# Two quantised attentions reordered: early second products, later rounding, some ACT work on VectorE

**Trace summary.** One profiled execution on the slowest core, in us unless ns is written; L12 is line 12 of the kernel. 1 busy time (PEld: TensorE's weight loads), 2 busy tenths in 40 slices (PEclk: granted clock), 3 DMA queues, 4 the chain that ended last, 5 costly groups with the idle time before them and its releaser, 6 DMA issues.

```text
span 264.6 us, 5600 instructions; the slowest of 8 cores (261.7 to 264.6 us)
## 1 busy us (share of the span) xinstructions
PE 236.6 (89%) x1959; PEld 191.2 (72%) x1959; DVE 174.3 (66%) x441; ACT 158.5 (60%) x444; POOL 29.9 (11%) x70
## 2 busy tenths in 40 slices
PE   7998999989999999974986997999988898989895
PEld 4766678759999999752664866789866555769674
DVE  2556789656989988668678984333564655698620
ACT  2293379835678887549836994525380293479632
POOL 0020200033001000012014430100100100100010
PEclk9999999999999999997798998899999999999999
DMA  6999999987689999999100000000000000000000
GB/s 134 270 241 250 363 323 330 305 258 241 240 238 255 319 298 274 322 307 322 61 2 1 2 2 0 0 2 0 1 2 1 0 2 0 2 0 2 5 0 17
DMA packets 23163, 35.70 MB, mean 135 GB/s; under 512 B 1976, under 2 KB 19584, under 8 KB 22512
## 3 DMA queue, kind: packets, MB, share of 16 engines
q1 hardware_dynamic: 22720, 35.02, 44.7%
q10 hardware_dynamic: 416, 0.33, 0.5%
HBM read 35.23 MB, written 0.11 MB: 134 GB/s over the span
## 4 chain that ended last, share of the span: by engine, by line
PE 51%; issue 21%; DVE 14%; POOL 6%; ACT 5%; DMA 2%; ACTq 0%; POOLq 0%; DVEq 0%
PE ring L696 8%; PE attn_out L893 7%; PE ring L882 5%; PE turned L782 4%; PE attn_out L840 4%; PE ring L873 3%; PE attn_out L857 3%; PE ring L763 3%; PE ring L703 2%; ACT P L1021 2%; PE attn_out L818 2%; PE ring L710 2%; DVE P_turned L1380 2%; DMA attn_w<-in_L_xattn_sa_wk_dram 2%; PE ring L755 2%
## 5 line engine op out<-in xcount | busy, mean ns | idle before, releaser
L1021 ACT ACTIVATE P<-ring,negm 112x112 f32<-112x112 f32 (+1 forms) x80 | 34.7, 447 | 19.3 <-DVE negm L1353 18.8
L782 PEld LDWEIGHTS turned<-ident,P 112*125 112x125 f32 (+1 forms) x208 | 29.4, 178 | 13.6 <-DVE P_turned L1380 5.0
L782 PE MATMUL turned<-ident,P 112*125 112x112 f32 (+1 forms) x208 | 35.7, 287 | 2.0 <-DVE P_turned L1380 1.6
L1353 DVE TENSOR_REDUCE negm<-ring 112x1 f32<-112x375 f32 (+1 forms) x44 | 24.3, 560 | 7.6 <-PE ring L763 4.7
L1380 DVE TENSOR_TENSOR P_turned<-turned,P_turned 125x336 f16<-125x336 f32 (+1 forms) x44 | 23.3, 531 | 4.8 <-ACT P_turned L1042 4.3
L1129 POOL TENSOR_TENSOR nrm<-mv,neghalf 112x1 f32<-112x1 f32 x11 | 6.4, 579 | 172.2 <-DVE mv L1206 172.2
L1042 ACT ACTIVATE P_turned<-turned 125x336 f16<-125x336 f32 (+1 forms) x44 | 20.8, 476 | 1.3 <-PE turned L782 1.2
L1021 ACT ACTIVATE P<-ring,negm,dmul 112x112 f32<-112x112 f32 (+1 forms) x32 | 17.6, 562 | 6.3 <-POOL negm L1137 6.3
L755 PE MATMUL ring<-keys_context_plain,keys_self 128*112 128x375 f16 x96 | 20.0, 328 | 0.3 <-DVE keys_self L1299 0.2
L1063 ACT ACTIVATE hid<-ring 128x448 f16<-128x448 f32 x16 | 8.7, 544 | 13.5 <-PE ring L882 8.9
L818 PEld LDWEIGHTS attn_out<-values_context,P_turned 125*128 125x128 f16 (+1 forms) x336 | 15.5, 98 | 1.8 <-DVE P_turned L1380 1.0
(11 more groups left out here) (214 smaller groups left out, 543.0 us busy)
## 6 DMA issues: line engine op xcount, KB each, us to landing
late_w<-in_L_xattn_e_w_dram SPq DMA_DIRECT2D x12, 1024.0 KB, 14.3
ff_w<-in_L_xattn_e_w_dram SPq DMA_DIRECT2D x2, 1024.0 KB, 17.6
attn_w<-in_L_xattn_e_w_dram SPq DMA_DIRECT2D x2, 1024.0 KB, 11.0
late_w<-in_L_xattn_wkv_dram SPq DMA_DIRECT2D x1, 2048.0 KB, 14.6
ff_w<-in_L_xattn_ff_w_dram SPq DMA_DIRECT2D x1, 2048.0 KB, 14.5
rows<-in_rows_dram SPq DMA_DIRECT2D x1, 1232.0 KB, 16.3
ff_w<-in_L_xattn_ff_w_dram SPq DMA_DIRECT2D x1, 1024.0 KB, 18.4
attn_w<-in_L_xattn_wq_dram SPq DMA_DIRECT2D x1, 1024.0 KB, 15.4
```

The costliest lines, as they stand in the source:

```text
L782: last = pe.transpose(TP[j % 2][0:w, i * T:(i + 1) * T], P[0:T, j % NP, i * w:(i + 1) * w], ident[0:T, 0:T])
L1021: last = act.activation(P[0:T, j % NP, cs], frm[0:T, cs], ACT.Exp, bias=negm[:, j % 4, i:i + 1], scale=scale, accum_out=sums[:, parity(L), ...
L1353: dve.tensor_reduce(negm[:, j % 4, 0:L.per], src, AX.X, ALU.max, negate=True).then_inc(s["max_done"], 1)
```

**Old kernel.**

| | us |
|---|---|
| median of 3 runs | 268.02 |
| profiled execution | 266.39 |
| its span, slowest core | 264.6 |
| PE busy | 236.6 (89%) |
| DVE busy | 174.3 (66%) |
| ACT busy | 158.5 (60%) |
| POOL busy | 29.9 (11%) |

**Reference program.**

```python
def _fq(x, delta, zp, n_bits):
    xi = _round_ste(x / delta) + zp
    xq = jnp.clip(xi, 0.0, 2.0 ** n_bits - 1.0)
    return (xq - zp) * delta

def _attn(x, ctx, wq, wk, wv, wo, bo, dq, dk, dv, dw):
    q, k, v = heads(x @ wq), heads(ctx @ wk), heads(ctx @ wv)
    sim = jnp.einsum('bhid,bhjd->bhij', _fq(q, dq, 128.0, 8), _fq(k, dk, 128.0, 8)) * SCALE
    attn = jax.nn.softmax(sim, axis=-1)
    out = jnp.einsum('bhij,bhjd->bhid', _fq(attn, dw, 0.0, 8), _fq(v, dv, 128.0, 8))
    return out.transpose(0, 2, 1, 3).reshape(b, n, D) @ wo + bo
h1 = _ln(x, ln1_g, ln1_b)
x = _attn(h1, h1, ...) + x          # L1A1
h2 = _ln(x, ln2_g, ln2_b)
x = _attn(h2, context, ...) + x     # L1A2
```

**Change tried.** In L1A1 both halves' products (k0 q0 k1 q1) are issued first. The second keys are rounded (kr1) ahead of the first maximum and masked (km1), all eight heads on VectorE, after the second; the second queries are rounded (qr1) after that. The values are rounded on VectorE, later, and no longer on ScalarE. In L1A2 the second queries' product stands behind the first's, their rounding in pass 1, and the mask of heads 4 to 7 in pass 2 instead of 1. Turns 9, 11 and 13 are scaled by VectorE instead of ScalarE. The nine constant matmuls ahead of the loop become two, and the two ahead of each turn's transposes become one from turn 12. The first half of the output projection (wh) moves two passes later, behind the last turn's transposes.

```diff
+SCALED_BY_DVE = [9, 11, 13]
-    "quant": "k0 q0 v s0 mx0 s1 mx1 ve ex0 k1 q1 rc0 ex1 s2 mx2 sp0 rc1 s3 mx3 tp0 ex2 sp1 te0 | ex3 rc2 tp1 av0 sp2 te1 |"
+    "quant": "k0 q0 k1 q1 kr1 s0 mx0 s1 mx1 v km1 qr1 ex0 rc0 ex1 s2 mx2 sp0 s3 mx3 rc1 ve tp0 ex2 sp1 te0 | ex3 rc2 tp1 av0 sp2 te1 |"
              " rc3 tp2 av1 sp3 te2 fin0 | tp3 av2 bits te3 tro0 | seed av3 |",
...
-        out += [("q", L, 0), ("qm", L, 0, 0)]
+        out += [("q", L, 0)] + ([("q", L, 1)] if L.quant else []) + [("qm", L, 0, 0)]
         if L in OPEN or L is L1A2:
-            out.append(("beat", L, {L0CA: 6, L1A2: 9}.get(L, 5)))
-        later = ({1: [("qm", L, 0, 1), ("q", L, 1)], 4: [("qm", L, 1, 0)], 6: [("qm", L, 1, 1)]} if L.quant else
+            out.append(("beat", L, {L0CA: 6, L1A2: 2}.get(L, 5)))
+        later = ({1: [("qr", L, 1)], 2: [("qm", L, 0, 1)], 4: [("qm", L, 1, 0)], 6: [("qm", L, 1, 1)]} if L.quant else
...
-            if n == (L.slots - 3 if L in (L0CA, L3CA) else half + 3):
+            if n == L.slots - 3:
                 out.append(("wh", L))
...
-                by = ("dve", "act") if not st[1].cross else ("act",)
+                by = ("dve", "act") if not st[1].cross else ("dve",) if st[2] in SCALED_BY_DVE else ("act",)
...
-                            for i in range(LOOP_BEATS if L is L1A2 else 1):
+                            for i in range(LOOP_BEATS if L is L1A2 and n < 12 else 1):
                                 pe.matmul(TP[j % 2][0:T, 0:4 * T], ident16[0:T, 0:T], causal16[:], start=True, stop=True)
...
-                    elif kind in ("ve", "kce") and L.quant:
+                    elif kind == "ve" and L.quant:
+                        pass
+                    elif kind == "kce" and L.quant:
...
+                    elif kind == "k" and L.quant and key not in plan.raw_mask:
+                        pass
...
+                    elif kind in ("q", "k") and L.quant and a[0] == 1:
+                        pass
+                    elif kind == "km":
+
+                        key = ("k", L.name) + a
+                        dve.scalar_tensor_tensor(kSI[:, a[0] * HT:(a[0] + 1) * HT, :],
+                                                 raw[:, raw_slot(key), 0:T].unsqueeze(1).to_broadcast([128, HT, T]), MAGIC,
+                                                 masks.unsqueeze(2).to_broadcast([128, HT, T]), ALU.subtract, ALU.mult
+                                                 ).then_inc(s["int_done"], 1)
+                    elif kind in ("q", "k", "qr", "kr", "ve", "kcq") and L.quant:
...
-                        for i in range(2):
+                        for i in range(1 if L.cross else 2):
                             cs = slice(i * L.keys, (i + 1) * L.keys)
                             last = dve.tensor_scalar(P[0:T, j % NP, cs], P[0:T, j % NP, cs], rq[:, j % 4, i:i + 1], MAGIC,
                                                      ALU.mult, ALU.add)
```

More of the change, by code:

```diff
@@ L313, in __init__ @@
         self.context_int = self.order(lambda k, L: k == "vcq")
-        self.raw_mask = self.order(lambda k, L: k == "k" and bool(L.quant))
+        self.raw_mask = {("k", L1A1.name, 0): 0}
         self.masked_q = self.order(lambda k, L: k == "qm")
@@ L580, in wait_raw @@
             eng.wait_ge(s["int_done"], plan.int[key] - 1)
-            done = sum(before[0] == "k" and v < plan.int[key] - 1 for before, v in plan.int.items())
-            if done:
-                eng.wait_ge(s["int_act"], done)
+            if any(before in plan.raw_mask and v < plan.int[key] - 1 for before, v in plan.int.items()):
+                eng.wait_ge(s["int_act"], 1)
         def quant_source(st):
@@ L740, in _ @@
                                 pe.wait_ge(s["int_done"], plan.int["k", L.name, mt] + 1)
-                                pe.wait_ge(s["int_act"], plan.raw_mask["k", L.name, mt] + 1)
+                                if mt == 0:
+                                    pe.wait_ge(s["int_act"], 1)
                             else:
@@ L1252, in _ @@
                         dve.tensor_scalar(vCI[:, c, :], raw_values[:, c], MAGIC, None, ALU.subtract).then_inc(s["context_int"], 1)
-                    elif kind in ("q", "k", "ve", "kcq") and L.quant:
-                        ringkey, p, n, which = quant_source(st)
+                    elif kind in ("q", "k") and L.quant and a[0] == 1:
[7 more added lines that the diff above has]
+                    elif kind in ("q", "k", "qr", "kr", "ve", "kcq") and L.quant:
+                        second = kind in ("qr", "kr")
+                        kind = kind[0] if second else kind
+                        key = (kind, L.name) + a
+                        ringkey, p, n, which = quant_source((kind, L) + a)
                         r = raw[0:p, raw_slot(key), 0:n]
-                        if kind in ("q", "k"):
+                        if kind in ("q", "k", "ve"):
                             wait_full(dve, ringkey)
@@ L1266, in _ @@
                         dve.wait_ge(s["clipped"], plan.int[key] + 1)
-                        if kind == "q" and L.cross:
+                        if kind == "q" and L.cross or kind == "k" and second:
                             continue
```

**Outcome.** The edit saved 0.83% of the run time.

The kernel took 266.38 us in the median of ten runs against 268.43 us for the kernel before: the ratio is 0.9917, with a 95% interval of 0.9893 to 0.9942. That is some 2.2 us (0.0083 times 268.4). Runs in which one die of the chip was held at a lower clock, or that lay over 1.5% above the fastest of their kernel, are left out of the ratios.

A forecast was written before the change was run, and what follows sets the result against it. ScalarE was taken to bound both attentions where the change acts, TensorE the tail. Terms 0.7 + 0.25 + 0.5 + 0.8 = 2.25 us, cut to 1.9 us for new waits, gave 266.1 us, range 264.7 to 267.7 us.

The forecast's parts named there:

- The first attention: First attention: masking of the second keys moves from ScalarE to VectorE, so exponentials start earlier; 0.7 us gained.
- the tail: End of second attention: half projection behind the last transposes, one constant matmul fewer per last turn; 0.8 us gained together.
- The opening of the second attention: Second attention's start: mask placed after turn 1's maximum shortens ScalarE's 0.79 us wait; 0.25 us gained.
- Three scalings on VectorE: Second attention: three scalings leave ScalarE, at most 1.9 us; VectorE's load lets only about 0.5 us be kept.
- The strongest way to the other side: Second attention: VectorE limits turns 9 to 15, TensorE's clock stays at half longer; 3 us lost against 2 gained, 269.5 us.

The follow-up runs named there:

- the kernels with the old tail: Three kernels: the one before, the first attention's part alone, and the whole change with its tail put back; ratios 1, 1.0001 and 1.0012.
- the first attention's part alone: The kernel before with only the first attention's new order and roundings, second attention as before; ratio 1.0001 (0.9950 to 1.0051).

**Why the prediction was right, and which of its steps were wrong.**

The forecast was 266.1 us (264.7 to 267.7); measured were 266.38 us, a ratio of 0.9917 (0.9893 to 0.9942). The total was right, but not for all of its reasons: one term had the wrong sign, one was nearly nothing, and one that paid for them wasn't in it. The first attention was 1.3 us worse than the forecast had it (0.6 us lost in its stage where 0.7 were to be gained), and the clock, which the sum left out, gave some 1.15 us on the cores that set the time. That these two cancel is luck.

**The main cause is the new tail of the second attention.** The half projection behind the last turn's transposes and one constant matmul instead of two in the last four turns, put alone into the kernel before, gave a ratio of 0.9921 (0.9885 to 0.9956), as good as the whole change; with them taken out of the whole change it was 1.0012 (where the four cores that ran undisturbed kept some 0.5 us of the gain). I had counted 0.8 us for the tail, and that is what it gives directly: from the last exponential to the next norm 5.97 us instead of 6.74 at full clock, 0.49 of it by the projection and 0.28 by the constants. The rest, which the sum had at nothing, is TensorE's clock. Its granted clock fell to 0.50 (1.2 GHz) around the end of the stage on eight of 24 cores of the kernels with the old tail. The kernel before then took 0.5 us more at the stage's end (7.2 us instead of 6.74) and 0.65 us more in the feed-forward stage (19.05 instead of 18.40); on one core with the first attention's part alone it was 1.06 us (19.46). With the projection moved, none of 56 cores showed it. On a core that would have fallen the new tail gives 1.25 us at the stage's end (7.2 less 5.97) and 0.65 us behind it, 1.9 us together, against 2.1 us by the ratio (0.0079 times 268.4). The time is that of the slowest of eight cores, so a fall on three of eight is paid in most runs: the slowest core's mean granted clock was 0.955 or less in 17 of 21 timed runs of the kernel before, and in 2 of 9 with the new tail alone. Why a core falls is shown only in part. In front of the fall TensorE was busy 0.97 of 2 us. The Trainium skill, in "TensorE: Matmul & The Clock Gate" (What's actually happening), has the clock follow how busy the engine has lately been. All eight falls came behind this gap, and so far the traces agree; but another core was busy 0.98 of 2 us in the same place and kept the full clock, so the gap alone doesn't decide.

**The first attention: 0.7 us to be gained; its stage lost 0.6.** The forecast moved the masking of the second keys to VectorE, to let ScalarE's exponentials start earlier. That the mask would fit into VectorE's slack was right for VectorE and wrong for GpSimd. While that one 1.08 us instruction runs, GpSimd's scaling of the negated maxima, on which the first exponential waits, stretches from 0.3 us each to 1.97 us for two, and the exponential comes 5.87 instead of 4.51 us after the first product. The stage went from 21.34 to 21.95 us on its quickest cores. With a wait that lets GpSimd finish first, the two took 0.31 and 0.30 us, the exponential came after 4.57, and the stage took 21.53 to 21.57 us on four cores. The Trainium skill, in the "GPSIMD Engine Reference" (Specifications), says that GpSimd's SBUF interfaces are shared with VectorE and that VectorE instructions with two SBUF inputs contend for them. The mask reads keys and masks from SBUF, so the trace agrees, 1.97 us for 0.6 us of work. Alone, this part gave 1.0001 (0.9950 to 1.0051), in which a loss of 0.6 us doesn't show.

**The opening of the second attention: 0.25 us, mis-sized.** The forecast priced a later place for the mask of heads 4 to 7: of the 0.79 us that ScalarE waited before its second exponential, 0.25 were to go, and 0.37 went. The larger part wasn't priced. At full clock the first exponential comes 5.99 us into the stage instead of 6.65, because the first score no longer stands behind nine constants; with the nine put back into the whole change it came at 6.85. By the ninth exponential much of it is gone: that comes at 15.76 on one core and 15.32 on another, against 15.69. TensorE was at half clock for 6.8 us of the loop on seven cores, where before the change it was for 3.4 us or not at all; that this is the reason is argued and not tested. With the nine constants back the ratio was 1.0008 (0.9970 to 1.0046), so without the short opening no gain is left in the kernel's time. The traces account for only part of these 2 us: the stage was 0.6 us longer in the mean, and some cores also lost time at a granted clock of 0.81 ahead of the changed code. The cores without such a stretch came out no faster than before the change either (266.3 us both).

**Three scalings on VectorE: 0.5 us; about 0.1.** The forecast took them from ScalarE and kept 0.5 of 1.9 us. The price of 0.40 us each was right, and so was the worry that VectorE becomes the limit (7.89 us busy of 8). With ScalarE scaling all turns the ratio was 0.9891, no worse than 0.9917; on two cores that compare, the last exponential came 0.32 us later and the rest took 0.22 us less.

**The strongest way to the other side** had VectorE at its limit in the later turns and TensorE longer at half clock in the loop, for 3 us. Both came true, but not at that price: with the first most of the scalings' gain was gone, and with the second, on most cores, the opening's.

Open is how the parts of the tail share out. The projection's move gave 0.9977 and with the constants 0.9921, about 1.5 us apart, and the constants' measured 0.28 us are only a part of that; the intervals overlap (0.9942 to 1.0012, and 0.9885 to 0.9956). On cores 4 to 7 alone the slowest took 266.3 us before, 265.2 with the move and 264.7 with both. And why a core enters a stage at half clock isn't settled: kernels with the same first attention did so on two of eight cores (before) and on five (before with the new tail).

**What to carry to other kernels.**

Where the time is that of the slowest of several cores, compare a stage on all of them: a fall of TensorE's clock on three cores of eight sets the time of most runs, and the profile of one core or one lucky execution hides it. Useful TensorE work that is not urgent is worth trying in front of the gap at a stage's end: here one projection's move took 0.49 us off the stage's end, and none of 56 cores fell behind it, though its ratio alone (0.9977, 0.9942 to 1.0012) isn't clear of noise. Constants that are to keep the clock up hold up what stands behind them: seven more ahead of the first score took 1.33 us of TensorE's time and delayed the first exponential by 0.86 us at full clock. Before a longer stage is put down to a change, look whether the stages ahead of it, with unchanged code, are longer too. Before work is moved onto a VectorE with slack, look at what GpSimd does in that moment, not only at VectorE's rows.

**What the runs showed of the hardware.**

A 128x896 masking instruction on VectorE with both tensors in SBUF (1.08 us) held up two 112x4 scalings on GpSimd from about 0.3 us each to 1.97 us together; issued after them it took 1.09 us and they 0.31 and 0.30. The same matmuls took 1.16 and 0.69 us at a granted clock of 0.50 and 1.00 (two 128x256 f32 projections). The same program, on the same input, enters a stage at either clock: the second attention's first exponential came 6.65 us into the stage on some cores and up to 7.84 on others, in kernels whose code up to there is the same. With the same work behind it, TensorE busy 0.97 and 0.98 of 2 us, one core fell to a granted clock of 0.50 and another kept 1.00. A granted clock of 0.81 came on the four cores of one die while TensorE was busy all the time (6.00 of 6 us).
